# Transposes in place of diagonal products for graph units 0 to 39, and a rearranged passage from the last unit to the expert phase

## The diff under test

**Units 0 to 39.** POOL no longer builds a diagonal: it multiplies `es` itself, in place, by the reciprocals, two instructions of 128 x 256. PE then turns each block with a transpose against the identity. From unit 40 on the diagonals stay. POOL's wait for `turn_p(n - 4)` now stands behind the reciprocal, and only from unit 44 on.

**Second weights.** High halves of experts 2 and 3 move to steps 50 and 54, of 4 and 5 to steps 68 and 69. Low halves of experts 0 and 1 stay in steps 44 and 47; 2 and 3 move to steps 66 and 67, 4 and 5 behind the tables in the bridge.

**Routing of batch 2.** Its logits, exponential and top 2 are done in steps 66 to 68, ahead of batch 3's `elu_out` of the second half; its choice is in step 71, ahead of batch 3's norm; its slots come right behind that norm, ahead of batch 3's logits.

**Smaller edits.** Fillers on PE: 9 in step 67, 14 in step 69, 46 behind `ranks(B - 1)`. ACT computes one gelu of one column before the tile loop, so that the table of gelu is loaded there.

```diff
-W2_STEP = {42: 0, 45: 1, 48: 2, 51: 3, 54: 4, 57: 5}
+W2_STEP = {42: 0, 45: 1, 50: 2, 54: 3, 68: 4, 69: 5}
+W2_LOW_STEP = {44: 0, 47: 1, 66: 2, 67: 3}
...
                 wait(pool, p_scaled, n - 1)
-                wait(pool, pt_full, n - 3)
...
+                if n >= LATE + 4:
+                    pool.wait_ge(pt_full, n - 3)
                 for i in range(2):
-                    ins = nc.gpsimd.tensor_scalar(diag(n)[:, i, :], ident[:, :], grv[:, n % 2, i:i + 1], None, ALU.mult)
+                    if n < LATE:
+                        ins = nc.gpsimd.tensor_scalar(es[:, n % RING, i, :], es[:, n % RING, i, :], grv[:, n % 2, i:i + 1], None, ALU.mult)
+                    else:
+                        ins = nc.gpsimd.tensor_scalar(diag[:, n % 4, i, :], ident[:, :], grv[:, n % 2, i:i + 1], None, ALU.mult)
...
+                    if k == 65:
+                        copy_x2(2)
+                    if k == 67:
+                        route_exp(2)
...
+            nc.scalar.activation(first_gelu[:, :], mhalf[:, 0:1], ACT.Gelu_apprx_tanh).then_inc(act_step, 1)
...
+                    if k == 68:
+                        route_logits(2)
+                        route_best(2)
                     if li >= 1 and r in (1, 5):
                         elu_out(li - 1, r // 4)
-                    if k == 69:
-                        route_logits(2)
...
+                    if k == 71:
+                        route_choose(2)
...
             steps()
-            route_choose(B - 2)
+            route_slots(B - 2)
             route_logits(B - 1)
-            route_slots(B - 2)
+            route_best(B - 1)
             route_choose(B - 1)
             route_slots(B - 1)
             tables()
...
+            low_w2(4)
+            low_w2(5)
             low_w2(E - 2)
...
+                        if n < LATE:
+                            ins = nc.tensor.transpose(dst, src, ident[:, :])
+                        else:
+                            ins = nc.tensor.matmul(dst, src, diag[:, n % 4, i, :], start=True, stop=True)
...
+                    if k == 66:
+                        logits(2)
+                    if k == 67:
+                        keep_warm(9, SB[1])
...
+                    if k == 69:
+                        keep_warm(14, SB[1])
...
             steps()
+            ranks(B - 2)
             turn_x2(B - 1)
             logits(B - 1)
-            ranks(B - 2)
             ranks(B - 1)
+            keep_warm(46, SB[1])
```

More of the change, by code:

```diff
@@ L1116, in steps @@
                         low_w1(W1_STEP[k - LOW_AFTER])
-                    if k - LOW_AFTER in W2_STEP:
-                        low_w2(W2_STEP[k - LOW_AFTER])
+                    if k in W2_LOW_STEP:
+                        low_w2(W2_LOW_STEP[k])
                     if k < UNITS:
@@ L1122, in steps @@
                         if k - 5 in X2_STEP:
+                            route_best(X2_STEP[k - 5])
                             route_choose(X2_STEP[k - 5])
@@ L1133, in route_logits, with route_best @@
                 nc.vector.tensor_copy(lmax[:, :], lmax[:, :]).then_inc(lexp_in, 1)
-            def route_choose(b):
+            def route_best(b):
                 dve.wait_ge(lexp, b + 1)
@@ L1499, in turn_p @@
                         c0 = 256 * i + 128 * jt
-                        ins = nc.tensor.matmul(ps[:, pb_bank("p", n), c0:c0 + 128], es[:, n % RING, i, 128 * jt:128 * jt + 128],
-                                               diag(n)[:, i, :], start=True, stop=True)
+                        dst, src = ps[:, pb_bank("p", n), c0:c0 + 128], es[:, n % RING, i, 128 * jt:128 * jt + 128]
+                        if n < LATE:
+                            ins = nc.tensor.transpose(dst, src, ident[:, :])
+                        else:
+                            ins = nc.tensor.matmul(dst, src, diag[:, n % 4, i, :], start=True, stop=True)
                 ins.then_inc(pt_full, 1)
@@ L1567, in steps @@
                             ranks(X2_STEP[k - 6])
-                    if k == 67:
-                        logits(2)
+                    if k == 69:
+                        keep_warm(14, SB[1])
             def turn_x2(b):
```

18 lines of the change are left out of this document (8 added, 10 removed).

## The program it belongs to

```python
x = _layernorm(x + attn(x))            # 32 heads of 8, 8 key heads, causal, RoPE
x = _layernorm(x + gat(ctx, adj=x))    # two GAT layers, 8 heads of 32, per sequence
x = _layernorm(x + moe(x))             # 8 experts, top 2, hidden 1024
```

```python
e = leaky_relu(attn_self[:, :, None] + attn_neigh[:, None, :], 0.2)
e = e + MASK_VAL * (1.0 - adj)[None, :, :]
alpha = jax.nn.softmax(e, axis=-1)
out = jnp.einsum('hnm,hmo->hno', alpha, feat) + b[:, None, :]      # then elu
```

## The kernel as it stood

| | |
|---|---|
| runs of the kernel | 598.79, 598.52, 597.04 us; median 598.52 |
| profiled execution, own time | 597.33 us |
| its span, first to last instruction | 595.3 us |
| busy in the span | PE 460.8, DVE 395.1, ACT 321.7, POOL 227.6 us |
| mean granted clock of PE | 0.858 of 2.4 GHz |

### One profiled run, no edit

The page is one execution under the profiler, slowest core; times in us unless marked ns, Lnnn a source line. Parts: engine busy times, 40 slices in busy tenths (PEclk is TensorE's granted clock), DMA queues, the critical chain, the costliest instruction groups (busy, mean ns, idle before and its releaser), DMA issues.

```text
span 595.3 us, 13050 instructions
## 1 busy us (share of the span) xinstructions
PE 460.8 (77%) x4291; PEld 319.7 (54%) x4292; DVE 395.1 (66%) x1068; ACT 321.7 (54%) x800; POOL 227.6 (38%) x326
## 2 busy tenths in 40 slices
PE   8786877599667998778997768764159999999930
PEld 4432344246545555555656657543157878878820
DVE  4979546635689667897548888783836655655525
ACT  1311431277256997356874876873327566566524
POOL 7000000125256555254445859896501212212214
PEclk9958899599788999875998785798559999999985
DMA  8431200072002995900002900001656656656424
GB/s 240 112 89 50 51 3 1 20 189 69 24 19 50 261 297 156 303 5 3 2 2 74 347 5 21 16 2 43 219 175 240 255 212 240 249 210 246 169 82 156
DMA packets 42874, 73.00 MB, mean 123 GB/s; under 512 B 4788, under 2 KB 35332, under 8 KB 39492
## 3 DMA queue, kind: packets, MB, share of 16 engines
q1 hardware_dynamic: 40152, 66.68, 35.7%
q0 software_dynamic: 1872, 5.13, 2.4%
q10 hardware_dynamic: 804, 0.60, 0.3%
HBM read 30.49 MB, written 17.65 MB: 81 GB/s over the span
## 4 chain that ended last, share of the span: by engine, by line
PE 44%; DVE 21%; ACT 13%; POOL 8%; issue 6%; DMA 6%; SPq 1%; ACTq 1%; POOLq 0%; DVEq 0%
PE ps L1651 9%; DVE w L976 6%; PE ps L1500 6%; PE ps L1426 5%; PE ps L1664 5%; POOL KS L638 3%; ACT w L751 3%; PE ps L1666 2%; ACT work L767 2%; PE ps L1444 2%; DVE work L1063 2%; POOL grv L635 2%; PE ps L1511 2%; PE ps L1368 1%; PE ps L1357 1%
## 5 line engine op out<-in xcount | busy, mean ns | idle before, releaser
L635 POOL TENSOR_TENSOR grv<-psums,mone 128x2 f32<-128x2 f32 x64 | 58.6, 916 | 99.9 <-ACT work L767 99.8
L976 DVE TENSOR_REDUCE w<-ps 128x2 f32<-128x512 f32 (+1 forms) x96 | 63.5, 687 | 41.4 <-PE ps L1360 35.9
L883 ACT ACTIVATE work<-ps,b1T 128x128 f32<-128x128 f32 x184 | 52.0, 365 | 44.0 <-PE ps L1651 44.0
L751 ACT ACTIVATE w<-ps 128x512 f32<-128x512 f32 x96 | 54.0, 601 | 39.0 <-PE ps L1399 27.4
L1063 DVE SCALAR_TENSOR_TENSOR work<-ps,sself,work 128x256 f32<-128x256 f32 x128 | 55.6, 475 | 27.3 <-ACT work L761 27.0
L767 ACT ACTIVATE work<-work,mx 128x256 f32<-128x256 f32 x128 | 63.8, 505 | 3.8 <-DVE mx L1070 3.7
L776 ACT ACTIVATE work<-ps 128x512 f32<-128x512 f32 x64 | 38.3, 598 | 50.4 <-PE ps L1500 50.2
L1664 PE MATMUL ps<-w,work 128*128 x184 | 61.0, 379 | 0.2 <-DVE work L1243 0.2
L1243 DVE TENSOR_TENSOR work<-work 128x512 f16<-128x512 f32 x46 | 31.7, 692 | 43.4 <-ACT work L888 43.4
L638 POOL TENSOR_SCALAR x2e<-ident,grv 128x128 f32<-128x128 f32 x80 | 57.2, 726 | 3.9
L1500 PE MATMUL ps<-x2e,work 128*128 128x128 f32 x320 | 51.5, 312 | 2.5 <-POOL x2e L638 1.0
(11 more groups left out here) (198 smaller groups left out, 983.6 us busy)
## 6 DMA issues: line engine op xcount, KB each, us to landing
w<-in_w SPq DMA_DIRECT2D x14, 1024.0 KB, 8.8
KS<-w SPq DMA_DIRECT2D x12, 1024.0 KB
work<-w SPq DMA_DIRECT2D x11, 1024.0 KB, 4.6
x_rows<-zero SPq DMA_DIRECT2D x8, 1161.0 KB, 11.6
work<-x_rows SPq DMA_DIRECT2D x23, 129.0 KB, 2.1
work<-in_w SPq DMA_DIRECT2D x2, 1024.0 KB, 5.5
w<-y_rows SPq DMA_DIRECT2D x8, 256.0 KB, 4.4
q_parts<-w SPq DMA_DIRECT2D x8, 192.0 KB, 2.8
```

Of the source, the lines that this page charges most:

```text
L635: nc.gpsimd.tensor_tensor(grv[:, n % 2, :], psums[:, n % RING, :], mone[:, :], ALU.pow).then_inc(recip_ready, 1)
L751: nc.scalar.activation(PT[:, g % 2, u, :], ps[:, SB[k % 2], :], ACT.Exp, scale=SCALE).then_inc(t_free, 1)
L883: ins = nc.scalar.activation(hid[:, P * f:P * f + P], ps[:, 2 + 2 * par + half, P * (f % 4):P * (f % 4) + P], ACT.Gelu_apprx_tanh, bias=b1 ...
L976: nc.vector.tensor_reduce(o, ps[:, s_bank(b, k), :].rearrange("p (h j) -> p h j", h=w), AX.X, ALU.max, negate=True).then_inc(s_free, 1)
```

## On the chip

New time over old: 0.988, so faster.

The changed kernel took **589.75 us** (median of 4 runs, 588.97 to 592.94), the kernel before 598.56 us beside it (597.04 to 598.79): a ratio of 0.988, 95% interval 0.985 to 0.990. That is 7.3 us less by the ratio and 8.8 between the medians, inside the range of 580 to 596, with the median 2.8 us above the point. The profiled execution took 589.87 us (span 587.8) where the one of before took 597.33 (595.3). The mean granted clock is 0.864 (before 0.858).

The account below looks back on a forecast made before the run. No single engine bounds units 0 to 39; from 350 us POOL's two lines lead the chain. The terms -5.0 - 4.5 + 1.5 - 2.2 - 1.1 = -11.3 take 597.3 to 586.0; forecast median 587 us, range 580 to 596.

Parts of the forecast that it names:

- Units 0 to 39, -5.0: Units 0 to 39: transposes replace fp32 products on PE, a little over half of at most 9.4 us arriving; POOL's longer pair free.
- the race: End of the steps: low_w2(2) on DVE may stop POOL in the last unit's diagonal, raising the cost to +2.6 us.
- rival 1: PE's clock falls with fewer matmul passes: no change (596 to 597 us), chance 0.12, or slower (600 to 625), chance 0.06.
- mild form: Only the two outer stretches of units 0 to 39 sink to 1.2 GHz; some 9 us reach the chain; chance 0.12.
- Units 40 to 63, -4.5: Units 40 to 63: fewer low halves stopping POOL and fewer high halves on ACT; two thirds of 6.7 us arrive.
- the 6.7: Units 40 to 63: 5.0 us from POOL steps no longer stopped plus 1.7 from ACT's high halves, taken as the bound.
- Rival 3: Units 48 to 63: POOL's relief goes nowhere because ACT and PE, at 1.2 GHz, set the pace; 591.5 us, chance 0.15.
- End of the steps, +1.5: Behind elu_out(7,0): two low halves and batch 2's routing queue on DVE ahead of elu_out(7,1), 1.5 us later.
- Bridge, -2.2: Bridge: slots 2.2 us sooner after turn_x2(3) starts, -0.9 from batch 2's queue and -1.3 from PE's higher clock; nothing shortens to landing.
- rival 2: Bridge: DVE's three low halves in a row stop POOL, last scatter lands 2.2 or 4.4 us later; 589.5 to 591.5, chance 0.15.
- Start of the experts, -1.1: First mm1: 46 fillers raise the clock, passes take 2 us less, but PE waits for low_w2(7); turn_x(2) 1.1 us sooner.

Follow-up runs that it names:

- e6: Changed kernel with fp32 products with the identity in place of the transposes in units 0 to 39; 597.04 us, ratio to the kernel before 0.998.
- e10: e8 with two bf16 filler products a unit on TensorE in units 4 to 39, ahead of its wait for GpSimd; 586.93 us, ratio 0.983.
- e2: Kernel before with only the second weights' halves moved as in the change; 596.6 us, ratio 0.997.
- e5: Changed kernel with one wait: DVE starts low_w2(2) only when GpSimd has finished unit 63's diagonals; 587.44 us, ratio 0.982.
- e3: Changed kernel without the fourteen fillers of step 69; 593.06 us, ratio to the kernel before 0.990.
- e7: Changed kernel with low_w2(2) behind the last diagonals, the bridge's low halves behind the last scatter, and nine fillers at step 69, not fourteen; 585.09 us, ratio 0.979.
- after: The changed kernel's first set of runs, which gave the first profile; 589.75 us, ratio to the kernel before 0.988.
- after_again: The changed kernel, unedited, run again on a second chip, which gave the second profile; 591.83 us, ratio to the kernel before 0.9896.
- e4: Changed kernel with one wait: DVE starts the bridge's low_w2(4) only when GpSimd has issued its last scatter; 590.02 us, ratio 0.987.
- e8: Changed kernel with low_w2(2) behind the last diagonals and the bridge's low halves behind the last scatter, all fourteen fillers kept; 585.91 us, ratio 0.982.
- e9: e8 with elu_parts(7,1) and elu_out(7,1) ahead of batch 2's exponentials and route_best(2); 582.95 us, ratio to the kernel before 0.9755.
- e1: Kernel before with only the in-place scaling and transposes of units 0 to 39; 595.0 us, ratio 0.9956.
- e11: e8 without the 46 fillers in front of the experts; 585.33 us, ratio to the kernel before 0.980.

## Afterwards

### Why the prediction was right, and where it was not

- **Units 0 to 39, -5.0: right.** 200.3 to 195.2, and e6 gives it to TensorE's passes. The half that didn't arrive was taken for DVE's and ACT's; no run shows that apart. GpSimd's pair, costed at nothing with 0.8 us more each: 1.9 us at the median, 0.7 more, at no cost that e6 shows. The prediction named a rule by which the longer GpSimd operations would hold DVE and make the sum 5 us worse: those 5 us are not there. By the Trainium skill, SBUF — State Buffer, section SBUF: two separate sides, whichever starts first holds the shared pair of ports for the whole instruction, and of DVE's operations only those in a mode with two ports or with two inputs in SBUF are meant. The prediction left that condition out. So masking (475 ns against 476) is no test of it; `low_w1` is, and there the trace disagrees: started 0.5 us behind GpSimd it took 2.27 us as always and GpSimd 3.50, and only the one at 186.80 lost 0.2. In the race DVE was 0.15 us ahead and GpSimd was the one stopped.
- **The clock, rival 1.** It went a small part of the way: from P0 to P40 TensorE was at 1.2 GHz for 55 us where before it was 44. The mild form had both outer stretches "sink to 1.2 GHz throughout", and that is the step that failed: their mean clocks are 0.73 and 0.80, the second even higher than the 0.77 of before. Nor did 9 us reach the chain; the time fell by the 5 us forecast, and e10 got the clock back at a loss. The Trainium skill, TensorE: Matmul & The Clock Gate, Part 4, says that transposes don't count as busy in the same way; the fall agrees in direction, but fewer passes of any kind could have caused it.
- **Units 40 to 63, -4.5: undersized.** -6.2 in the first profile, -8.3 in the second, and -9.1 for the weights alone. The mechanism was right: DVE's and GpSimd's busy time fell by 7.4 and 6.8 us. The step at fault is "I take two thirds" of 6.7, and the 6.7 itself, given as the bound: the second profile and e2 went past it. Four GpSimd steps of 2.5 us and more went, not three; the fourth (380.72, 2.94) wasn't on the chain before. Rival 3 falls.
- **End of the steps, +1.5: right in one of two cases.** +1.4 in the first profile, +6.1 in the second, of which 2.1 only reflect that elu_out(7,0) came sooner. The race had been named ("if low_w2(2) stops POOL in the last unit's diagonal"), with +2.6. Its price was too small: both diagonals are stopped (5.24 us for 1.19), and agg(7,1), nine slow fillers and turn_z queue behind them. The wait of e5 takes 4.4 us off the whole; part of that is the fillers' delay of the next point, which goes with it.
- **Not in the sum at all: +2.1 from elu_out(7,1) to turn_x2(3).** "The nine and fourteen fillers on PE lie in pauses" is the step that failed. They were costed at 0.22 us each; TensorE had cooled and they took 0.43, so that fourteen outlast the pause by 1.6 us, and turn_z lost 0.5. In the second case it is the nine that stand in the way.
- **Bridge, -2.2: half right.** T to S fell by 2.2 as worked out, to T + 7.9. e3 and e7, where turning and logits ran at 1.2 GHz, have 9.1 and 8.9: so 1.0 to 1.2 us are the queue's (forecast 0.9) and 1.0 to 1.3 the clock's (forecast 1.3). But the landing did not stay where it was: rival 2's blocked scatter came in every profile of the changed kernel without the second wait (5.00 us; 4.50 in e2), and from slots to turn_x(0) it is 1.1 us longer, not 2.2. The 3.56 us from the end of the low half to the landing, on which rival 2 counted, are 2.49 here (424.65 to 427.14).
- **Start of the experts, -1.1: wrong, +0.3.** Two steps failed. "The passes may then take 2 us less": the clock fell once more at 431.6, when the first mm1 began, and it took 4.42 us where it had taken 4.78. And low_w2(7) wasn't what turn_x(2) waited for: it was the third tile's rows, asked for only behind x_parts(0) (the chain's piece at 433.10, 3.58 us). I had read the DVE row next to the wait and not the chain. The rows come last in six profiles (TensorE idle for 0.8 to 2.5 us: after, after_again, e4, e6, e8, e9); in before and e1, e3, e5, e7, e10 and e11 mm1 itself does.

The sum by the table: units 0 to 39 -5.0, 40 to 63 -6.2, end of steps +1.4, to T +2.1, to S -2.2, to X0 +1.1, to X2 +0.3, and the untouched stretches +1.2 and -0.2: -7.6, against -11.3 forecast. The forecast's point was too low mostly by the fillers and the two late steps, and by 1.0 us in the untouched stretches, which is chance; the underestimate in units 40 to 63 hid 1.7 us of it. That the whole came within 3 us of the point is in that part luck. The unlucky case, after_again, is 3.2 us longer.

### To carry to other kernels

Where two engines become ready within tenths of a microsecond, and the long instruction of one stops the other, write the order down with a wait: here one wait on the diagonals is worth 4.4 us, more than half of what the change as a whole brought. A filler that keeps an engine warm has a price at the cold speed, and it must be counted in the queue ahead of the next critical instruction. Before a wait's releaser is named, follow the chain through the DMA that starts behind it.
